# Two-layer graph attention: layer 2's attention row by a trip through DRAM, a projection evicted in halves, a scale by e, and the mean subtraction shared by two engines

### What does this kernel compute?

```python
h = jnp.maximum(_layernorm(x, axis=-1), 0.0)
# gat_layer(x, mask, W, a_src, a_dst, bias, concat):
xl = (x @ W).reshape(B, N, H, F)
asrc = jnp.einsum('bnhf,hf->bnh', xl, a_src)
adst = jnp.einsum('bnhf,hf->bnh', xl, a_dst)
e = jax.nn.leaky_relu(asrc[:, :, None, :] + adst[:, None, :, :], 0.2)
e = jnp.where(mask[..., None], e, NEG_INF)
attn = jax.nn.softmax(e, axis=1)
out = jnp.einsum('bsdh,bshf->bdhf', attn, xl)
# layer 1: 4 heads of 128, concatenated, + b1, then elu
# layer 2: 1 head of 256, mean over heads, + b2
h = jax.nn.elu(gat_layer(h, mask, W1, att_src1, att_dst1, b1, concat=True))
h = gat_layer(h, mask, W2, att_src2, att_dst2, b2, concat=False)
return x + h
```

### Which lines change?

- Layer 2's row: the column of `xl2` is written to DRAM and read back broadcast to all partitions; GpSimd adds the mask (`zpre2`), and ScalarE reads that from SBUF. The split, the transposes, the copy and the two matmuls go, except that the last two graphs get their scores by two matmuls from a diagonal matrix. Graph 0's layer 1 row comes by a matmul from a diagonal matrix too.
- Layer 1's projection runs half by half (six matmuls for half 0, six for half 1), each half with its own semaphores and its own eviction.
- `xl` and the elu carry a factor e: `rstd` and `b1` are scaled up, the attention columns and `W2` down, so the elu's exponential has a scale in place of a bias tile.
- The mean is subtracted by ScalarE for even graphs and by GpSimd for odd ones.
- The order of the operations of each engine, and the stage offsets, are new.

```diff
 # SyncE
+                b = t - 14
+                if graph(b) and b < NB - 2:
+                    wait(sp, f"col2_out{b % 4}", 16 * (b // 4 + 1))
+                    wait(sp, "zpre2_ready", b - 3)
+                    sp.dma_start(arow2[:, b % 4], a2_scr[b].rearrange("s a -> (s a)").partition_broadcast(128))\
+                      .then_inc(S[f"row2_in{b % 4}"], 16)
...
+                b = t - 12
+                if graph(b) and b < NB - 2:
+                    g, c = b // G, b % G
+                    wait(sp, "xl2_ready", b + 1)
+                    sp.dma_start(a2_scr[b], xl2[:, g % 3, c, DO:DO + 1]).then_inc(S[f"col2_out{b % 4}"], 16)
 # GpSimd
+                b = t + 9
+                if graph(b) and b % 2 == 1:
+                    g, c = b // G, b % G
+                    q = b % 2
+                    wait(pool, "mv_ready", b + 1)
+                    wait(pool, "hT_done", b - 1)
+                    pool.tensor_scalar(hn[:, q], xs[:, b * D:(b + 1) * D], mean_var[:, g % 3, c, 0:1], None,
+                                       ALU.subtract).then_inc(S["hn_ready1"], 1)
...
+                b = t - 4
+                if graph(b) and b < NB - 2:
...
+                    pool.tensor_tensor(zpre2[:, q], arow2[:, b % 4], maskT[:, g % MS, c], ALU.add).then_inc(S["zpre2_ready"], 1)
...
-                    split(xl2[:, g % 3, :, DO], cols2_res[:, :], [cols2_part[:, g % 2, NP * p:NP * p + 4] for p in range(3)],
-                          3 * g, "cols2_step", "cols2_ready")
 # ScalarE
+                    act.activation(z2[:, q], zpre2[:, q] if b < NB - 2 else p_o2[:, q, 0:128], ACT.Prelu,
+                                   bias=xl2[:, g % 3, c, DO + 1:DO + 2], alpha=SLOPE).then_inc(S["z2_ready"], 1)
...
-                    act.activation(rows2[:, g % 2], p_rows2, ACT.Copy).then_inc(S["rows2_ready"], 1)
...
+                b = t + 8
+                if graph(b) and b % 2 == 0:
...
+                    act.activation(hn[:, q], xs[:, b * D:(b + 1) * D], ACT.Identity, bias=neg_mean[:, g % 3, c:c + 1])\
+                       .then_inc(S["hn_ready0"], 1)
...
-                    act.activation(elu_exp[:, q], p_o1[:, :], ACT.Exp, bias=minus_one[:, :]).then_inc(S["eexp_ready"], 1)
+                    act.activation(elu_exp[:, q], p_o1[:, :], ACT.Exp, scale=1.0 / E).then_inc(S["eexp_ready"], 1)
 # TensorE
-                    nc.tensor.matmul(p_o2[:, q, 0:128], ident_bf[:, :], maskT[:, g % MS, c, :], start=True, stop=False)
-                    nc.tensor.matmul(p_o2[:, q, 0:128], pick[:, c, :], rows2[:, g % 2], start=False, stop=True)\
-                      .then_inc(S["score2_done"], 1)
...
+                    wait(pe, "xl0_ready", b)
+                    for c in range(KC):
+                        for n, w in enumerate((w1_hi, w1_lo)):
+                            nc.tensor.matmul(p_xl[:, 0, 0:XW], hT_hi[:, q, c, :], w[:, c, 0, :],
+                                             start=(c == 0 and n == 0), stop=False)
+                    for c in range(KC):
+                        mm = nc.tensor.matmul(p_xl[:, 0, 0:XW], hT_lo[:, q, c, :], w1_hi[:, c, 0, :],
+                                              start=False, stop=(c == KC - 1))
+                    mm.then_inc(S["xl0_done"], 1)
 # VectorE
-                    dve.scalar_tensor_tensor(out=xl[:, b % XS], in0=p_xl[:, :, 0:XW], scalar=rstd[:, g % 3, c:c + 1], in1=b1_all[:],
-                                             op0=ALU.mult, op1=ALU.add).then_inc(S["xl_ready"], 1)
+                    dve.scalar_tensor_tensor(out=xl[:, b % XS, 0], in0=p_xl[:, 0, 0:XW], scalar=rstd[:, g % 3, c:c + 1], in1=b1_all[:, 0],
+                                             op0=ALU.mult, op1=ALU.add).then_inc(S["xl0_ready"], 1)
```

More of the change, by code:

```diff
@@ L159, in body @@
             def body(t):
[L160 to L163, removed]
+                b = t - 6
+                if graph(b) and b > 0:
+                    wait(sp, f"acol_out{b % 4}", 16 * ((b + 3) // 4))
+                    wait(sp, "zpre_ready", b - 4)
                     sp.dma_start(arow[:, b % 4], a_scr[b].rearrange("s a -> (s a)").partition_broadcast(128))\
                       .then_inc(S[f"arow_in{b % 4}"], 16)
-                b = t - 2
+                if t % G == 0 and group((t + 4) // G):
+                    g = (t + 4) // G
+                    if g >= 2:
+                        load_x(g)
+                b = t - 4
+                if graph(b) and b > 0:
+                    wait(sp, "xl0_ready", b + 1)
+                    sp.dma_start(a_scr[b], xl[:, b % XS, 0, FEAT:XW]).then_inc(S[f"acol_out{b % 4}"], 16)
+                b = t - 14
[4 more added lines that the diff above has]
+                      .then_inc(S[f"row2_in{b % 4}"], 16)
+                if t % G == 0 and group((t - 4) // G):
+                    g = (t - 4) // G
+                    wait(sp, "mask_ready", g + 1)
+                    wait(sp, "zpre2_ready", G * (g - MS + 1))
+                    wait(sp, "zpre_ready", G * (g - MS + 1) - 1)
+                    sp.dma_start(maskT[:, g % MS], neg_mask[:, g % 2].rearrange("p c n -> p (c n)"), transpose=True)\
+                      .then_inc(S[f"maskT_in{g % 2}"], 16)
+                if t % G == 0 and group((t + 4) // G):
+                    g = (t + 4) // G
+                    if g >= 1:
+                        wait(sp, "mask_ready", g - 1)
+                        load_adj(g)
+                b = t - 19
                 if graph(b):
@@ L216, in constants @@
                 pool.memset(ident[:, :], 0.0).then_inc(S["const_ready"], 1)
[L217 to L219 removed]
+                pool.memset(ones[:, :], E).then_inc(S["const_ready"], 1)
+                pool.wait_ge(S["const_ready"], 1)
                 pool.affine_select(out=ident[:, :], in_=ident[:, :], compare_op=ALU.not_equal, fill=1.0,
                                    base=0, pattern=[[-1, 128]], channel_multiplier=1).then_inc(S["ident_ready"], 1)
[L222 to L226, removed]
                 pool.wait_ge(S["ident_ready"], 1)
@@ L272, in body @@
-            def body(t):
-                if t == -13:
-                    w2_products()
-                b = t + 8
+            def body(t):
+                b = t + 9
[6 more added lines that the diff above has]
+                                       ALU.subtract).then_inc(S["hn_ready1"], 1)
+                b = t + 4
+                if graph(b) and b > 0:
+                    g, c = b // G, b % G
+                    q = b % 2
+                    if b == 1:
+                        pool.wait_ge(S["row0_done"], 1)
+                    wait(pool, f"arow_in{b % 4}", 16 * ((b + 3) // 4))
+                    wait(pool, f"maskT_in{g % 2}", 16 * (g // 2 + 1))
+                    wait(pool, "z_ready", b - 1)
+                    pool.tensor_tensor(slots(zpre[:, q]), arow[:, b % 4].rearrange("p (s a) -> p a s", a=4),
+                                       maskT[:, g % MS, c].unsqueeze(1).to_broadcast([128, 4, 128]), ALU.add)\
+                        .then_inc(S["zpre_ready"], 1)
+                b = t + 2
+                if graph(b):
+                    q = b % 2
+                    wait(pool, "rden_ready", b + 1)
+                    wait(pool, "turn_done", b - 1)
+                    pool.tensor_tensor(slots(prob[:, q]), slots(e[:, q]), rden[:, q].unsqueeze(2).to_broadcast([128, 4, 128]), ALU.mult)\
+                        .then_inc(S["prob_ready"], 1)
+                if t == -2:
+                    w2_low()
+                if t == -10:
+                    w1_low()
+                if t == -5:
+                    w2_products()
+                if t % G == 0 and group((t + 8) // G):
+                    g = (t + 8) // G
+                    layernorm_scale(g)
+                b = t - 4
+                if graph(b) and b < NB - 2:
+                    g, c = b // G, b % G
+                    q = b % 2
+                    wait(pool, f"row2_in{b % 4}", 16 * (b // 4 + 1))
+                    wait(pool, f"maskT_in{g % 2}", 16 * (g // 2 + 1))
+                    wait(pool, "z2_ready", b - 1)
+                    pool.tensor_tensor(zpre2[:, q], arow2[:, b % 4], maskT[:, g % MS, c], ALU.add).then_inc(S["zpre2_ready"], 1)
+                b = t
@@ L440, in body @@
             def body(t):
-                b = t + 4
+                b = t - 3
                 if graph(b):
-                    g, c = b // G, b % G
+                    q = b % 2
+                    wait(pe, "h1T_lo_ready", b + 1)
+                    for h in range(H):
+                        mm = nc.tensor.matmul(p_xl2[:, 0:YW], h1T_lo[:, q, h * 128:(h + 1) * 128], w2_hi[:, h, :],
+                                              start=False, stop=(h == H - 1))
+                    mm.then_inc(S["xl2_done"], 1)
@@ new lines, in body @@
+                b = t + 7
+                if graph(b):
+                    q = b % 2
+                    wait(pe, f"hn_ready{b % 2}", b // 2 + 1)
+                    wait(pe, "hT_lo_ready", b)
```

(173 more changed lines are left out.)

399 lines of the change are left out of this document (134 added, 265 removed).

### What did one profiled run look like?

How to read it: one execution, slowest core, us unless ns; L and a number is a source line. 1 busy time by engine, 2 the same in 40 slices (tenths; PEclk the granted TensorE clock), 3 DMA queues, 4 the chain that set the end, 5 groups by cost and what they waited for, 6 DMA issues and landing times.

```text
span 367.6 us, 10468 instructions
## 1 busy us (share of the span) xinstructions
PE 345.5 (94%) x2801; PEld 330.9 (90%) x2801; DVE 322.0 (88%) x923; ACT 335.7 (91%) x1236; POOL 283.8 (77%) x308
## 2 busy tenths in 40 slices
PE   4759899999999999999999999999999999999975
PEld 3757798999999999999999999999999999998862
DVE  2587988899999999999999999999999998877855
ACT  3249999999999999999999999999999999999743
POOL 5537999998878889797978889797978788787520
PEclk9999999999999999999999999999999999999999
DMA  6787273436463343537353453645432323241112
GB/s 202 241 154 165 86 132 89 130 88 135 102 143 113 107 124 109 143 117 159 108 133 110 131 118 102 130 117 160 115 83 65 102 89 95 64 126 41 40 58 87
DMA packets 55113, 42.37 MB, mean 115 GB/s; under 512 B 20616, under 2 KB 46864, under 8 KB 55056
## 3 DMA queue, kind: packets, MB, share of 16 engines
q1 hardware_dynamic: 55040, 41.70, 43.2%
q10 hardware_dynamic: 16, 0.00, 0.0%
HBM read 31.07 MB, written 8.52 MB: 108 GB/s over the span
## 4 chain that ended last, share of the span: by engine, by line
PE 80%; ACT 7%; issue 4%; DVE 3%; POOL 3%; DMA 2%; SPq 1%; ACTq 0%; DVEq 0%; POOLq 0%
PE p_xl L502 15%; PE p_xl L523 14%; PE p_o L488 14%; PE p_o L542 7%; PE p_xl L531 7%; PE p_xl L549 7%; PE p_turn L464 7%; PE p_hT L512 3%; ACT e L348 2%; PE p_o L475 2%; DMA b_all<-in_L_gnn_b_dram 2%; ACT z L374 2%; POOL zpre L299 1%; PE p_o L452 1%; PE p_o L453 1%
## 5 line engine op out<-in xcount | busy, mean ns | idle before, releaser
L281 POOL TENSOR_TENSOR h1T_lo<-h1T,h1T_hi 128x512 fp32r<-128x512 f32 x64 | 86.3, 1349 | 39.9 <-DVE h1T L694 28.5
L348 ACT ACTIVATE e<-z,minus_top 128x128 f32<-128x128 f32 x256 | 102.5, 446 | 0.0
L299 POOL TENSOR_TENSOR zpre<-arow,maskT 128x512 f32<-128x512 f32 x64 | 91.5, 1430 | 5.4 <-DMA arow<-a_scr 5.4
L374 ACT ACTIVATE z<-zpre,xl 128x128 f32<-128x128 f32 x256 | 84.4, 441 | 0.1
L290 POOL TENSOR_TENSOR prob<-e,rden 128x512 f32<-128x512 f32 x64 | 66.6, 1040 | 11.1 <-DVE rden L602 9.9
L523 PE MATMUL p_xl<-w_hi,h1T_hi 128*128 128x258 f32 x256 | 69.6, 304 | 0.4 <-DVE xl L596 0.4
L488 PE MATMUL p_o<-probT,xl 128*128 128x128 f32 x512 | 68.8, 277 | 0.4
L523 PE MATMUL p_xl<-w_lo,h1T_hi 128*128 128x258 f32 x256 | 64.2, 282 | 0.0
L502 PE MATMUL p_xl<-w_hi,hT_hi 128*128 128x260 f32 x256 | 57.2, 305 | 7.0 <-DVE xl L587 6.1
L488 PEld LDWEIGHTS p_o<-probT,xl 128*128 128x128 f32 x512 | 62.2, 192 | 1.6 <-issue 1.4
L348 ACT ACTIVATION_READ_ACCUMULATOR e<-z,minus_top 128x1 f32 x256 | 62.6, 246 | 0.0
(11 more groups left out here) (82 smaller groups left out, 797.2 us busy)
## 6 DMA issues: line engine op xcount, KB each, us to landing
arow<-a_scr SPq DMA_DIRECT2D x64, 256.0 KB, 3.6
out_dram<-result SPq DMA_DIRECT2D x64, 128.0 KB, 3.4
xs<-in_x_dram SPq DMA_DIRECT2D x15, 512.0 KB, 5.3
adj_raw<-in_adj_dram SPq DMA_DIRECT2D x16, 256.0 KB, 4.1
a_scr<-xl SPq DMA_DIRECT2D x64, 2.0 KB, 2.0
arow<-in_L_gnn_W_dram SPq DMA_DIRECT2D x2, 256.0 KB, 3.2
w<-in_L_gnn_W_dram SPq DMA_DIRECT2D x1, 512.0 KB, 7.3
xs<-in_x_dram SPq DMA_DIRECT2D x1, 384.0 KB, 6.2
```

The costliest lines, as they stand in the source:

```text
L281: pool.tensor_tensor(h1T_lo[:, q], h1T[:, q], h1T_hi[:, q].bitcast(fp32), ALU.subtract)\
L299: pool.tensor_tensor(slots(zpre[:, q]), arow[:, b % 4].rearrange("p (s a) -> p a s", a=4), maskT[:, g % MS, c].unsqueeze(1).to_broadcast([ ...
L348: last = act.activation(e[:, q, its], z[:, q, its], ACT.Exp, bias=minus_top[:, q, a:a + 1], accum_out=den[:, q, a:a + 1])
L374: last = act.activation(z[:, q, its], zpre[:, q, its], ACT.Prelu, bias=xl[:, b % XS, 1, FEAT + a:FEAT + a + 1], alpha=SLOPE)
```

### What were the times without the change?

| | |
|---|---|
| median of 3 runs | 370.67 us (368.96 to 372.22) |
| profiled execution | 369.47 us |
| its span | 367.6 us |
| TensorE matmul busy | 345.5 us (94%) |
| ScalarE busy | 335.7 us (91%) |
| VectorE busy | 322.0 us (88%) |
| GpSimd busy | 283.8 us (77%) |

### What was expected?

TensorE was taken to set the pace, at about 4.9 us per graph against 5.08; 0.18 us saved in some 62 graphs is 11 us, plus 1 us in the fill, taking 370.67 us to 358.5 us, range 350 to 368.

### Faster or slower?

The changed kernel takes 532.21 us (527.33 to 536.08, 4 runs) against 371.45 us (368.96 to 373.69, 4 runs): a ratio of 1.42, 95% interval 1.412 to 1.430. Two of its four executions took 527 to 529 us and two 536 us, and the ratio goes by the two faster ones. The profiled execution took 527.33 us, with a span of 525.4 us. The kernel is 42% slower, where a fall to 358.5 us was forecast.

The account below looks back on a forecast made before the run.

Parts of the forecast that it names:

- the new trip through DRAM costs nothing if the schedule leaves it an iteration or more, as it does: Layer 2's column written to DRAM and read back as a row: no cost, given an iteration or more in the schedule.
- The strongest way to slower: GpSimd, nearly full at 4.8 us, also waits within each graph: pace 5.2 us, kernel 378 us; slower by over 1%: 0.09.
- Its subtraction of the mean: GpSimd subtracts the mean for every second graph, estimated at 0.3 us per graph.
- layer 2's sum: GpSimd's sum for layer 2's row: a quarter of the 1430 ns row sum, about 0.4 us.
- its busy time: GpSimd's work per graph rises from 4.3 us to about 4.8 us, still below the other engines.
- The rest of the sum: TensorE's pace falls from 5.08 to about 4.9 us: 0.18 us in some 62 graphs, 11 us, plus 1 us of fill.
- The two matmuls removed: Layer 2's score matmuls hold TensorE 0.12 us per graph; they go for 62 graphs, with each group's small transpose.
- the halved projection: Layer 1's projection by halves lets the next start before the whole bank is read; 1 us, counted in the fill.
- the shared subtraction: ScalarE gives up half its mean subtractions, 17.7 us or 0.28 us per graph; with its row copy, counted as 0.25 us.

### Why was the prediction wrong?

**The main cause.** The changed kernel writes layer 2's attention column to DRAM for 62 of the 64 graphs, 128 pieces of 4 bytes to neighbouring places. That write takes long to land and delays the transfers behind it, and GpSimd, which adds the mask to the rows that come back from DRAM, waited 167.9 us for them. With the places 64 bytes apart, with the same number of packets and bytes, the kernel took 360.97 us instead of 532.21 us; with the write left out, 361.15 us (in both, the row was read from another place in DRAM, in the same size); with pieces of 16 bytes, written side by side and read back, 362.87 us. So 167 to 171 us, about 2.7 us for each of 62 writes, belong to the closeness of the 4-byte places, and the rest of the change makes the kernel about 3% faster. Whether reading back 4-byte places that were just written adds to it was not run by itself.

**How the write reaches the critical engines.** Layer 1's row, the results and the loads of x go through the same DMA queue. In the changed kernel GpSimd idled 137.6 us for layer 1's row, against 5.4 us before, and 30.3 us for layer 2's; with the places 64 bytes apart it was 3.6 and 0.8 us. The two differences make 163.5 of the 166.3 us between the spans of these two kernels. In all 37 waits for layer 1's row and all 16 for layer 2's, the row had been issued before GpSimd stood idle. Layer 1's rows that were waited for took 11.4 us in the middle, where 3.6 us was the median before; at 3.6 us, 34 of the 37 would have been in time. So GpSimd waited for slow transfers. SyncE issues in order, and it also stood 113.3 us at the read of layer 2's row until the column had landed, with layer 1's next rows behind it. That can only have shortened the lead with which rows were issued; how much shorter the kernel would be without this stand was not run. That unrelated transfers are late because of the write is shown by two kernels with such a column that nobody reads, added to the kernel before and alike but for the spacing: side by side, an unrelated result store landed in 9.1 us, 64 bytes apart in 3.9 us, and the kernels took 1054.85 and 727.16 us.

**The step that failed: "the new trip through DRAM costs nothing if the schedule leaves it an iteration or more, as it does".** The trip was priced at nothing by the distance in the schedule alone, with nothing for how long the write would take and nothing for what it would do to other transfers. With the places 64 bytes apart the distance was enough: the column landed in 2.8 us, and SyncE never stood at the read of layer 2's row. Side by side it was not: where SyncE waited for the column, it took about 12 us. Layer 1's own column, 16 bytes from each partition, landed in 2.0 us in the kernel before, and 4 bytes from each partition may look like a lighter version of it. They were the heavier one: in the changed kernel the column landed in 5.2 us with the places 8 bytes apart and 3.6 us with 16, and when it was added to the kernel before and read by nobody, in 7.9 us side by side and 1.4 us at 64 bytes.

The Trainium skill, page "DMA: Bandwidth & Descriptors", section Specifications, says that below 512 bytes a transfer is done as a read-modify-write. The runs agree that short pieces can be dear, but not that 4 bytes always are: at 64 bytes apart the column landed in 2.8 us and cost the kernel nothing that shows. What mattered here was how many pieces fall close together. The reading that close pieces wait for one another's read and write fits the landings, but no run shows the memory itself.

**The strongest way to slower named the wrong engine.** It had GpSimd nearly full, with a pace of 5.2 us and 378 us in all. GpSimd did become nearly full where the transfers were healthy: 48.56 of 50 us with the places 64 bytes apart. Its subtraction of the mean took 979 ns for each second graph, 0.49 us per graph, where 0.3 us was estimated; layer 2's sum took 433 ns, as estimated (0.4 us). Over the run its busy time rose by 0.57 us per graph, from 283.8 to 320.5 us, where 0.5 us was counted. The pace there was still 4.95 us per graph.

**The rest of the sum held.** The forecast was 4.9 us per graph against 5.08 us, and 358.5 us in all. With the places 64 bytes apart, the sums of layer 1's row start 4.95 us apart over 40 graphs in the middle of the run, against 5.12 us in the kernel before, and the kernel took 360.97 us. Single intervals there lie between 4.0 and 5.8 us, since graphs take turns with extra work; this one is near the mean (GpSimd, start and length first):

```profile
199.70 1.43 POOL L284 TENSOR_TENSOR zpre<-arow,maskT 128x512 f32<-128x512 f32 x1
...
204.65 1.44 POOL L284 TENSOR_TENSOR zpre<-arow,maskT 128x512 f32<-128x512 f32 x1
```

TensorE is busy in 50.00 of 50 us there. The two matmuls removed, the halved projection and the shared subtraction gave about what was counted for them together; they were not timed one by one. TensorE's busy time fell by 0.10 us per graph over the run, from 345.5 to 339.3 us, where 0.12 us was counted; where the rest of the 0.17 us comes from is not shown.

**The clock followed, it did not lead.** In the changed kernel TensorE's granted clock was 0.88 of full speed from 200 to 250 us, between its two levels of 1.2 and 2.4 GHz, with TensorE busy 38.47 of 50 us; with the places 64 bytes apart it was 1.00, with TensorE busy throughout.

### What carries over to other kernels?

A column written to DRAM as one 4-byte value per partition, side by side, was not a small transfer here: write wider pieces (16 bytes here) or give the values room (16 or 64 bytes apart, timed here with the row read from elsewhere), and read from the trace how long it takes to land, not only how far off its reader is. When every engine's idle time rises while the DMA share rises and the GB/s fall, look for the transfer whose packets cost others their time. And a wait put into an in-order issue queue is paid by all that stands behind it: one wait for an event a little later in the schedule, with a write that landed in 1.4 us, took the kernel before from 371 to 727 us.

### What did the runs show that was not expected?

- Time by distance of the 4-byte places, with packets and bytes the same: 532.21 us side by side, 383.97 us at 8 bytes, 363.24 us at 16, 360.97 us at 64 (in the last three the row was read from elsewhere). At which length of the stretch the effect ends is open; 16 bytes are nearly enough here.
- The cost of the write shows in transfers that have nothing to do with it: the loads of x landed in 10.1 us against 5.3 us in the kernel before, the results in 8.4 us against 3.4 us. It does not show in the 4-byte packets themselves: their median in the trace is 9 ns side by side and 64 bytes apart alike, while the mean packet of 1 KB takes 142 ns against 48 ns.
- GpSimd subtracts a per-partition value from 128 x 256 values in 979 ns (with the places 64 bytes apart), against 553 ns for ScalarE's operation on the same tile in the kernel before.
- The kernel before could not bear a wait of SyncE for layer 2's projection ahead of the next row's load: SyncE waited 528.0 us there over 64 times, even with a write that landed in 1.4 us.
